# Contraction rows of a feed-forward block: scaled at other places, and on another engine from the ninth join on

## The edit

Own rows 0 to 7 of the contraction are scaled at other places in the loop of the up weights (`OWN_AT`), and rows 16 to 23 in pairs after the first four gelus of the second chunk. From join 8 on VectorE makes the other row (`scale_other`), in pairs between its splits; GpSimd makes rows 0 to 7 and adds all 24. `other_rows` has four buffers instead of two, and both row tiles lie 4 x 512 bytes lower, over `g_lo`, so that one more split waits for the last join.

```diff
-        own_rows = s.over("own_rows", g_at + 12 * HT0 * CH + 20 * CH, [P, 4, D], F32)
-        other_rows = s.over("other_rows", g_at + 12 * HT0 * CH + 20 * CH + 16 * D, [P, 2, D], F32)
+        own_rows = s.over("own_rows", g_at + 12 * HT0 * CH + 16 * CH, [P, 4, D], F32)
+        other_rows = s.over("other_rows", g_at + 12 * HT0 * CH + 16 * CH + 16 * D, [P, 4, D], F32)
...
         # ScalarE
                 keep(i)
                 if i == 5:
                     square(0)
-                if i >= 4 * 4:
-                    scale_own(i - 4 * 4)
+                if i in OWN_AT:
+                    scale_own(OWN_AT.index(i))
...
             square(2)
-            for i in range(2 * HT0, 2 * HT0 + 2):
-                scale_own(i)
             for j in range(HT0):
                 gelu(HT0 + j)
                 if j < 4:
-                    scale_own(2 * HT0 + 2 + j)
-                if j == 4:
-                    scale_own(3 * HT0 - 2)
-                    scale_own(3 * HT0 - 1)
+                    scale_own(2 * HT0 + 2 * j)
+                    scale_own(2 * HT0 + 2 * j + 1)
...
         # VectorE
+            def scale_other(i):
+                st, t = down_items[i]
+                dve.wait_ge(joined, max(i - 3, i // HT0 * HT0))
+                dve.tensor_scalar(other_rows[:, i % 4, :], down_ends(st)[0][:, t ^ (1 << (st - WITHIN)), :], fold.factors(1, st, t)[1], None,
+                                  ALU.mult).then_inc(scaled_too, 1)
...
-                if n == HT0 + 5:
+                if n == HT0 + 4:
                     dve.wait_ge(joined, len(down_items))
...
                 split(j)
+                if j >= 4:
+                    scale_other(2 * j)
+                    scale_other(2 * j + 1)
             for j in range(HT0):
                 split(HT0 + j)
+                if j < 4:
+                    scale_other(2 * HT0 + 2 * j)
+                    scale_other(2 * HT0 + 2 * j + 1)
...
         # GpSimd
-                pool.tensor_scalar(other_rows[:, i % 2, :], src[:, t ^ (1 << (st - WITHIN)), :], fold.factors(1, st, t)[1], None, ALU.mult).then_inc(scaled_too, 1)
+                if i < HT0:
+                    pool.tensor_scalar(other_rows[:, i % 4, :], src[:, t ^ (1 << (st - WITHIN)), :], fold.factors(1, st, t)[1], None, ALU.mult).then_inc(scaled_too, 1)
                 pool.wait_ge(scaled_too, i + 1)
                 pool.wait_ge(scaled, i + 1)
-                pool.tensor_tensor(dst[:, t, :], own_rows[:, i % 4, :], other_rows[:, i % 2, :], ALU.add).then_inc(joined, 1)
+                pool.tensor_tensor(dst[:, t, :], own_rows[:, i % 4, :], other_rows[:, i % 4, :], ALU.add).then_inc(joined, 1)
...
+OWN_AT = (12, 13, 14, 15, 17, 19, 21, 23)
```

## What the kernel has to compute

```
h = einsum("bsd,dh->bsh", x, W_exp) + b_exp          # 256 -> 1024
h = butterfly(h, up_weights, 1024)                   # 10 stages of 2x2 mixes
h = gelu(h + up_bias)
h = butterfly(h, down_weights, 1024)
y = einsum("bsh,hd->bsd", h, W_con) + b_con + down_bias   # 1024 -> 256
```

## The kernel as it stood

| what | value |
|---|---|
| median of 3 runs | 2241.51 us (2239.05 to 2242.14) |
| the profiled execution | 2235.04 us, span 2233.2 us |
| TensorE busy | 2056.2 us (92%) |
| GpSimd busy | 1426.0 us (64%) |
| VectorE busy | 1293.1 us (58%) |
| ScalarE busy | 1014.3 us (45%) |
| mean granted clock of TensorE | 0.981 |

### One profiled run, no edit

How to read it: one execution, slowest core, us unless ns; L and a number is a source line. 1 busy time by engine, 2 the same in 40 slices (tenths; PEclk the granted TensorE clock), 3 DMA queues, 4 the chain that set the end, 5 groups by cost and what they waited for, 6 DMA issues and landing times. The chain is left out here.

```text
span 2233.2 us, 29757 instructions
## 1 busy us (share of the span) xinstructions
PE 2056.2 (92%) x10466; PEld 1107.1 (50%) x10466; DVE 1293.1 (58%) x2512; ACT 1014.3 (45%) x1700; POOL 1426.0 (64%) x809
## 2 busy tenths in 40 slices
PE   6899999999988989999999996889898998989986
PEld 4345454454446734444445442455545555555544
DVE  5666666676354456666667634555646364654643
ACT  2444544544455344454454441454454545445441
POOL 3189999999855118999999984563434646353421
PEclk9999999999999999999999998799999999999998
DMA  5000000000120000000000014310102112010102
GB/s 163 4 1 10 11 10 6 10 11 10 53 85 0 1 10 1 10 10 11 6 10 10 11 52 150 104 39 20 38 19 85 27 47 70 20 38 19 38 1 75
DMA packets 58971, 72.35 MB, mean 32 GB/s; under 512 B 22435, under 2 KB 33880, under 8 KB 58328
## 3 DMA queue, kind: packets, MB, share of 16 engines
q1 hardware_dynamic: 54540, 69.01, 10.2%
q10 hardware_dynamic: 4300, 1.64, 0.3%
HBM read 41.14 MB, written 12.58 MB: 24 GB/s over the span
## 5 line engine op out<-in xcount | busy, mean ns | idle before, releaser
L718 POOL TENSOR_TENSOR att_psum_p<-att_probs,att_psum_p 128x1024 f32<-128x1024 f32 (+1 forms) x342 | 811.3, 2372 | 61.3 <-ACT att_probs L786 17.7
L839 DVE TENSOR_REDUCE att_mx<-att_ring 128x1 f32<-128x400 f32 (+1 forms) x1024 | 521.8, 567 | 259.5 <-PE att_ring L945 257.3
L786 ACT ACTIVATE att_probs<-att_st 128x1024 f32<-128x1024 f32 (+1 forms) x416 | 416.5, 1023 | 330.4 <-PE att_st L977 239.6
L999 PE MATMUL att_av<-att_probs,att_v 128*64 128x512 f32 (+1 forms) x1664 | 400.1, 605 | 0.0
L2123 POOL TENSOR_TENSOR l_raw<-l_raw,l_rden 128x512 f32<-128x512 f32 x128 | 132.8, 1039 | 251.5 <-DVE l_rden L2081 251.5
L945 PE MATMUL att_ring<-att_k_hi,att_q_hi 64*128 64x400 f32 (+1 forms) x1024 | 268.5, 406 | 11.2 <-DVE att_kd L822 5.6
L945 PEld LDWEIGHTS att_ring<-att_k_hi,att_q_hi 64*128 64x128 f32 x1024 | 145.5, 184 | 183.9 <-DVE att_mx L839 107.1
L977 PE MATMUL att_st<-att_q_hi,att_kd_hi 64*128 64x512 f32 (+1 forms) x832 | 198.7, 426 | 2.2 <-ACT att_v L778 1.4
L999 PEld LDWEIGHTS att_av<-att_probs,att_v 128*64 128x64 f32 (+1 forms) x1664 | 102.7, 136 | 192.6 <-issue 166.5
L1970 ACT ACTIVATE l_raw<-l_raw,l_low 128x256 f32<-128x256 f32 x256 | 127.8, 500 | 125.5 <-DVE l_low L2073 124.7
L977 PE MATMUL att_st<-att_q_lo,att_kd_hi 64*128 64x512 f32 (+1 forms) x832 | 181.7, 392 | 0.0
(11 more groups left out here) (254 smaller groups left out, 3430.2 us busy)
## 6 DMA issues: line engine op xcount, KB each, us to landing
l_t_sin<-l_raw SPq DMA_DIRECT2D x256, 64.0 KB, 2.0
o_scratch<-att_o_sb SPq DMA_DIRECT2D x32, 256.0 KB, 2.4
all_table<-in_c_rotary_dram SPq DMA_DIRECT2D x8, 1024.0 KB, 5.6
all_wqkv<-in_L_ffn_wqkv_dram SPq DMA_DIRECT2D x2, 1536.0 KB, 9.4
l_w<-in_L_ffn_w_dram SPq DMA_DIRECT2D x2, 1364.0 KB, 6.7
load_xin<-in_x_dram SPq DMA_DIRECT2D x4, 512.0 KB, 8.2
ctx_hn<-o_scratch SPq DMA_DIRECT2D x8, 256.0 KB, 4.9
ffn_o<-o_scratch SPq DMA_DIRECT2D x2, 1024.0 KB, 7.9
```

The source lines that it names most:

```text
L718: pool.tensor_tensor(psum_p[0:rows, g % 2, :, :], probs[0:rows, n % PBUFS, :, :], a[0:rows], ALU.add).then_inc(summed, 1)
L786: act.activation(probs[0:rows, n % PBUFS, :, :], st[0:rows, n % 2, :, :], ACT.Exp, scale=DH ** -0.5).then_inc(exped, 1)
L839: dve.reduce_max(mx[:, g % 2, 4 * h + u, t:t + 1], ring[:, (r + h) % RINGS, 0:MCOLS[t][1]], AX.X).then_inc(ring_read, 1)
L999: last = pe.matmul(av[halves[h], :], v[0:rows, kt, cols], probs[0:rows, n % PBUFS, h, :], start=kt == 0, stop=kt == KT - 1)
```

## Timing with the edit

The edit saved 0.52% of the run time.

The kernel takes 2227.97 us, median of 5 runs (2227.45 to 2231.91), against 2241.51 us for the kernel before in 5 runs of its own. By the medians that is 13.5 us less. The ratio of the runs is 0.9948 with a 95% interval of 0.9933 to 0.9962, which is 11.7 us less, between 8.5 and 15.0 us.

The account below looks back on a forecast made before the run. The block was taken to wait for its contraction weights, with the TensorE-bound rest passing gains on. 0.7 us at the start, 7.5 us idle and 2.5 us of clock made 10.7 us: 2241.5 to about 2231 us, range 2225 to 2239.

Parts of the forecast that it names:

- The early rows: Own rows 0 to 3 made in the second up stage: first joins run as weights land, first activation about 5 us sooner.
- The start of the up products: Bound by earlier products on TensorE, so it moves by under 1 us; about 0.7 us in the sum.
- The late joins: From the ninth join ScalarE and VectorE set the pace, not GpSimd; last join near 682 us instead of 692.6.
- The idle time: TensorE between 660 and 700 us: 7.5 us of its 9.8 us idle would go.
- The clock: TensorE's low granted clock from 660 to 700 us, worth at most 5.2 us: 2.5 us would be won.
- The rival of VectorE's queue: VectorE's splits stand behind scalings that wait for joins, and TensorE waits for them: near 2247 us; slower had chance 0.05.

## Review

### Why the prediction was right

**The main cause.** Each of the 24 joins of the contraction weights adds an own row, scaled by ScalarE, and another row. The late joins were paced by GpSimd, which scaled the other row (923 ns) and added the two (730 ns) for each, and TensorE stood 6.11 us for the last one. Moving 16 scalings to VectorE, with the buffers and the order that go with it, won 8.49 us of the block when done alone; the block goes from TensorE's first output product to its first down product. Making the first own rows earlier won 4.87 us when done alone. Together they won 13.63 us of the block (70.68 to 57.05 us), and the kernel's median fell by 13.5 us. When GpSimd was made to go on with the 16 scalings, into a tile that nobody reads, the same change won 2.49 us of the block.

**The early rows: right.** The forecast was that the first joins would run as soon as the weights land, and the first activation would come about 5 us sooner. It came 25.72 us after the first output product instead of 30.78, 5.06 us sooner, and TensorE's wait of 2.73 us before the fifth hidden tile vanished. In the kernel before, the first own row had stood in ScalarE's list behind a row of the up weights, and that one waited 4.60 us for VectorE, which was in a reciprocal for most of that time:

```profile
634.50 3.35 DVE L1463 RECIPROCAL bf_w_up<-bf_w_up 128x512 f32<-128x512 f32 x1
...
639.47 0.48 ACT L1325 ACTIVATE ffn_hid<-fold_exp_u,fold_big 128x257 f32<-128x257 f32 x1 [4.60 <-DVE fold_exp_u L1432]
```

The start of the up products was put at 0.7 us sooner, bound by TensorE's own earlier products. It is 1.07 us sooner, and TensorE is busy all through the 19.84 us before it. A join by GpSimd alone took 1.71 us from start to start, where the forecast had 1.65 us.

**The late joins: right.** They were to be paced by ScalarE and VectorE, with the last join near 682 us and 0.8 us of the wait of 6.11 us left. GpSimd now waits 9.1 us for VectorE's rows, the last join ends at 683.1 us, and TensorE's wait is 0.98 us. Of the two engines it is ScalarE that sets the pace: in the last eight joins it works without a wait, 1.97 us for two of them. VectorE's scaling was priced at 0.48 us at most, from an operation of nearly that width, and takes 0.346 us in the median.

**The idle time: right, and closer than the working.** 7.5 us of TensorE's idle time was to go, out of 9.8 us between 660 and 700 us; between the first up product and the first down product 7.53 us went, out of 11.37 us. That they agree so closely is luck: the two long waits alone gave 2.73 + 5.13 = 7.86 us, and a wait for ScalarE's squares, which the forecast does not have, grew from 0.4 to 1.33 us.

**The clock: the term that was mis-sized.** The sum gave the clock 2.5 us, about half of a bound of 5.2 us that came from the mean granted clock of 0.91 and 0.83. The same products took 5.07 us less busy time, nearly the whole bound, and this is most of the gap between the 10.7 us forecast and the 13.6 us of the block. The forecast gave no reason for the half, although both long waits were to shrink. Before, the 5 us behind the wait of 6.11 us ran at a granted clock of 0.50, the 1.2 GHz level; after, behind 0.98 us, they ran at 1.00, the 2.4 GHz level. From the first contraction matmul to the first down product this is worth 9.44 - 6.68 = 2.76 us, and the other 5.07 - 2.76 = 2.31 us were saved between the first up product and the contraction, where the 5 us behind the wait of 2.73 us had run at 0.66. The granted clock of these stretches before comes to 5 x 0.34 + 9.45 x 0.31 = 4.6 us, by my estimate; what made up the other 0.4 us is open. The Trainium skill says in "TensorE: Matmul & The Clock Gate", section "HAM oscillation — how this bites in real kernels", that a wait between groups of matmuls can set the array back to the low clock, so that the next group starts cold. The runs agree: behind waits of 5.04, 6.11 and 6.73 us eight contraction matmuls took 3.78 us, and behind waits of 0.96 and 0.98 us they took 1.99 and 2.00 us.

**The rival of VectorE's queue: it did not come.** The fear was that VectorE's splits, in line behind scalings that wait for joins, would hold TensorE. A split makes the low part of an activation. Within the block VectorE's splits wait for a join once, for 1.4 us, and the trace of the kernel after has no wait of TensorE for a split between the first up product and the contraction. ScalarE's pace of 1.97 us, an activation and two own rows, leaves VectorE room for a split of 0.69 us and two scalings of 346 ns. With GpSimd kept at its 16 scalings TensorE did wait for a split, 1.70 us, when ScalarE had stood 3.77 us for GpSimd's joins.

The four buffers, the pairing of ScalarE's late rows and the one split more that waits for the last join were not tried by themselves. All three are part of the 8.49 us, and how much of it is theirs is not shown.

### What to carry to other kernels

When one engine both prepares and merges, look at its time per item beside the idle time of the engines that feed it: here moving 0.92 us per item to an engine that does it in 0.35 us made the joins wait for their input, not the other way round. A small producer that sits behind an unrelated long wait in program order (here a row of 0.5 us behind a reciprocal of 3.35 us on another engine) can hold a whole chain; moving it and the rows behind it a few items earlier won 4.87 us here. When a change removes a TensorE wait that is followed by matmuls at the low clock, count those matmuls' excess in full beside the wait: here 5.1 us of busy time on 7.5 us of idle time.

### What the runs showed of the hardware that was not expected

GpSimd's scaling of one 128x256 row by a factor per partition takes longer (922 ns) than its add of two such rows (732 ns), and VectorE does the scaling in 346 ns, 2.7 times as fast.

VectorE's scaling is not independent of GpSimd. With GpSimd doing only adds between its waits, VectorE's 16 scalings took 340 to 485 ns; with GpSimd scaling and adding, without a wait from 669.62 us on, they took 345 to 859 ns, median 449, and GpSimd's own scalings stretched to 1078 ns. Two of VectorE's rows and the instructions of GpSimd that they ran beside:

```profile
L1435 DVE TENSOR_SCALAR ffn_other_rows<-ffn_con,fold_big x1: 345/345/345, 670.8 to 670.8; 128x256 f32<-128x256 f32 x1
L1435 DVE TENSOR_SCALAR ffn_other_rows<-ffn_con,fold_big x1: 859/859/859, 681.4 to 681.4; 128x256 f32<-128x256 f32 x1
...
670.39 1.01 POOL L1539 TENSOR_SCALAR ffn_spare<-ffn_con,fold_big 128x256 f32<-128x256 f32 x1
681.33 0.73 POOL L1542 TENSOR_TENSOR ffn_con<-ffn_own_rows,ffn_other_rows 128x256 f32<-128x256 f32 x1
```

The row of 859 ns began during an add and ended about 0.15 us after it. The row of 345 ns lay wholly within a scaling of GpSimd, which took 1.01 us instead of 0.92. The trace does not show what they contend for. The Trainium skill says in "SBUF — State Buffer", section "Who interferes with whom", that a scaling in a two-port mode on VectorE and a GpSimd instruction exclude each other on a shared port pair, which the first to issue holds for its whole instruction. The row beside the add fits that, the row within the scaling does not fit its last part, and no run shows in which mode the scalings ran.

The length of a wait alone did not order the clock. With only the first own rows made earlier, a wait of 2.10 us was followed by matmuls of 0.63 us, and the next 5 us had a granted clock of 0.67. In the kernel before, one of 2.71 us, in a later layer, was followed by matmuls of 0.39 us and 5 us at a clock of 1.00, as its rows show:

```profile
1706.43 0.70 PE L1786 MATMUL l_banks<-l_inv_parts,all_sel_t 128*128 128x512 f32 x2 [2.71 <-DVE l_inv_parts L2036]
...
1706.43:1711.43 5.00, 5.00 (x22) 4.10 (x23) 5.00 (x7) 0.69 (x1) 3.61 (x3) 1.00 0.00 0
```

What separates them was not tried.
